# Query and key copies split by piece, and a reordered last batch, in a two-layer transformer kernel

## The diff under test

The copies of q and k become two steps each: the copies of the high piece wait only for that piece, and those of the middle and low pieces each wait for their own. In the last stage (g = 7) the second copy of the input goes to `xa` in place of `x2`, as soon as `xa` has been read; the output product may begin when 16 heads are through, without waiting in the plan for that copy or its bias; and the first tile's base product may be placed ahead of the second tile's gate product. In the plan, transfers are served in the order in which they came. All priorities in `SHIFT` have new values, with two more columns, for the first and the last stage; the loads issued before the plan begins are unchanged. The two tables of numbers (`TRANSFER`, `SHIFT`) are cut here, and so are the places where only `x2` became `sums(g)`.

```diff
+SINGLE = ("route_max", "route_exp", "route_rank", "route_weight", "hwt", "hwt_high", "hwt_low", "x_load", "x2_load")
...
@@ -91,7 +100,7 @@
         steps[(kind, *at)] = (engine, length, after, take, give, landing)
 
     def spread(g, n, u):
-        return ("expand", g, n, u) if g or not u else ("expand_k", g, n)
+        return ("spread_low", g, n, u) if g or not u else ("spread_low_k", g, n)
...
         for n in range(HALVES):
             for u in range(2):
-                add(*(("expand", (g, n, u), "SP") if g or not u else ("expand_k", (g, n), "ACT")), 3.9, [("piece_low", g, 1 if a else n, u), ("st", b, PAIRS * (n + 1) - 1)], landing=2.5)
+                own = (g, n, u) if g or not u else (g, n)
+                queue = "SP" if g or not u else "ACT"
+                kind = "" if g or not u else "_k"
+                add("spread_high" + kind, own, queue, 1.95, [("piece_high", g, 1 if a else n, u),
+                                                             ("st", b, PAIRS * (n + 1) - 1)])
+                add("spread_low" + kind, own, queue, 1.95, [("piece_low", g, 1 if a else n, u), ("spread_high" + kind, *own)])
...
-                add("s_max", (g, h), "DVE", 0.56, [("s", g, h), ("peak_pieces", b, h // GH)])
+                add("s_max", (g, h), "DVE", 0.61, [("s", g, h), ("peak_pieces", b, h // GH)])
...
-        add("x2_load", (g,), "SP", 0.5, [("y_store", b, 1)] if g else [("turn", 0, 1, 1)], landing=4.0)
+        add("x2_load", (g,), "SP", 0.5, [("xt", g, 1)] if g == STAGES - 1 else [("y_store", b, 1)] if g else [("turn", 0, 1, 1)], landing=4.0)
...
         for t in range(NT):
             ends = g == STAGES - 1
-            first = [("at_low", g, 0 if ends else 1), ("x2_load", g)]
+            first, held = [("at_low", g, 0 if ends else 1)], [("x2_load", g)]
             if g % NB == 0:
                 first.append(lows((N_OUT if a else N_B + KC) - 1))
             if not a:
                 add("x2_bias", (g, t), "POOL", 1.28, [("x2_load", g)])
-                first.append(("x2_bias", g, t))
+                held.append(("x2_bias", g, t))
+            first += [("ffn", b, 1, KC)] if ends else held
             for c in range(KC):
                 add("wo", (g, t, c), "PE", 0.69, first if c == 0 else [("wo", g, t, c - 1)] + [("at_low", g, 1)] * (c == KC // 2),
                     take="products" if c == 0 else None)
-            add("wo_out", (g, t), "DVE", 0.69, [("wo", g, t, KC - 1)], give="products")
+            add("wo_out", (g, t), "DVE", 0.69, [("wo", g, t, KC - 1)] + held, give="products")
...
             add("h", (g, t), "PE", 0.97, [("x2t_low", g, t), ("hwt", b), lows(N_GATE - 1)], take="products")
             add("h_out", (g, t), "DVE", 0.65, [("h", g, t)], give="products")
             for c in range(KC + 1):
-                first = [("x2t_low", g, t), ("x2_plus", g, t), lows(N_LOW - 1), ("h", g, 1)]
+                first = [("x2t_low", g, t), lows(N_LOW - 1)] + ([] if ends else [("x2_plus", g, t)]) + ([] if ends and t == 0 else [("h", g, 1)])
                 add("ffn", (g, t, c), "PE", 0.69, (first if c == 0 else [("ffn", g, t, c - 1)]) +
                     ([("hwt_low", g)] if c == KC else []), take="products" if c == 0 else None)
-            add("ffn_out", (g, t), "DVE", 0.69, [("ffn", g, t, KC)], give="products")
+            add("ffn_out", (g, t), "DVE", 0.69, [("ffn", g, t, KC), ("x2_plus", g, t)], give="products")
...
     for k in steps:
-        first, apart = shift.get(k[0], (0.0, 0.0))
-        rank[k] += first + apart * (k[1] if len(k) > 2 else 0)
+        first, apart, begin, end = (*shift.get(k[0], ()), 0, 0, 0, 0)[:4]
+        rank[k] += first
+        if len(k) > 2 or k[0] in SINGLE:
+            rank[k] += apart * k[1] + (begin if k[1] == 0 else end if k[1] == STAGES - 1 else 0)
...
-                    if best is None or rank[k] < best[0]:
-                        best = (rank[k], k)
+                    place = came.get(k, 0.0) if engine == "moves" else rank[k]
+                    if best is None or place < best[0]:
+                        best = (place, k)
...
+                        came[u] = now
     return order, now
 
...
 
+        def sums(g):
+
+            return xa if g == STAGES - 1 else x2
+
+        def x2_landed(g):
+
+            return (S["x2_last"], 16) if g == STAGES - 1 else (S["x2_in"], 16 * (g + 1))
+
...
+
+        def half(n):
+
+            return slice(WIDE * GH * n, WIDE * GH * (n + 1))
 
...
             def x2_load(g):
 
-                if g:
+                if g == STAGES - 1:
+                    sp.wait_ge(S["xt_done"], v_tile(g, 1))
+                elif g:
                     sp.wait_ge(S["y_stored"], 16 * NT * g)
                 else:
                     sp.wait_ge(S["turned"], 2 * NT)
-                sp.dma_start(x2[:, :, :], source(g)).then_inc(S["x2_in"], 16)
+                sp.dma_start(sums(g)[:, :, :], source(g)).then_inc(x2_landed(g)[0], 16)
 
             def y_store(g, t):
                 sp.wait_ge(S["y_ready"], v_tile(g, t))
                 dst = mid if g < NB else out
                 first = g % NB * SEQ + t * P
-                sp.dma_start(dst[first:first + P, :], x2[:, t, :]).then_inc(S["y_stored"], 16)
-
-            def expand(g, n, u):
-
-                sp.wait_ge(S["piece_low"], turn_no(g, NT - 1 if g < NB else n, u))
+                sp.dma_start(dst[first:first + P, :], sums(g)[:, t, :]).then_inc(S["y_stored"], 16)
+
+            def spread(g, n, u, low):
+
+                t = NT - 1 if g < NB else n
                 if g:
                     sp.wait_ge(S["st_done"], NP * (g - 1) + PAIRS * (n + 1))
-                heads = slice(WIDE * GH * n, WIDE * GH * (n + 1))
                 for r, piece in enumerate((PIECES_Q, PIECES_K)[u]):
-                    sp.dma_start((qt, kt)[u][r:FENCE:SLOTS, heads, :], pieces_t[:, u, piece, WIDE * n:WIDE * (n + 1), :])\
+                    if (piece > 0) == low:
+                        sp.wait_ge(S[("piece_high", "piece_mid", "piece_low")[piece]], turn_no(g, t, u))
+                        sp.dma_start((qt, kt)[u][r:FENCE:SLOTS, half(n), :],
+                                     pieces_t[:, u, piece, WIDE * n:WIDE * (n + 1), :]).then_inc(S[f"qk_in{n}"], 16)
+                if g == NB and u == 1 and low:
+                    sp.dma_start(kt[ALIBI:PEAK, half(n), :].bitcast(mybir.dt.uint16), c_none)\
                         .then_inc(S[f"qk_in{n}"], 16)
-                if g == NB and u == 1:
-                    sp.dma_start(kt[ALIBI:PEAK, heads, :].bitcast(mybir.dt.uint16), c_none)\
-                        .then_inc(S[f"qk_in{n}"], 16)
+
+            def spread_high(g, n, u):
+                spread(g, n, u, False)
+
+            def spread_low(g, n, u):
+                spread(g, n, u, True)
 
             sp.dma_start(xa[:, :, :], source(0)).then_inc(S["xa_in"], 16)
             sp.dma_start(nmt_f[:, :], c_ident).then_inc(S["ident_in"], 16)
...
-            def expand_k(g, n):
-
-                act.wait_ge(S["piece_low"], turn_no(g, NT - 1, 1))
-                heads = slice(WIDE * GH * n, WIDE * GH * (n + 1))
+            def spread_k(g, n, low):
+
                 for r, piece in enumerate(PIECES_K):
-                    act.dma_start(kt[r:FENCE:SLOTS, heads, :], pieces_t[:, 1, piece, WIDE * n:WIDE * (n + 1), :])\
-                        .then_inc(S[f"qk_in{n}"], 16)
+                    if (piece > 0) == low:
+                        act.wait_ge(S[("piece_high", "piece_mid", "piece_low")[piece]], turn_no(g, NT - 1, 1))
+                        act.dma_start(kt[r:FENCE:SLOTS, half(n), :],
+                                      pieces_t[:, 1, piece, WIDE * n:WIDE * (n + 1), :]).then_inc(S[f"qk_in{n}"], 16)
+
+            def spread_high_k(g, n):
+                spread_k(g, n, False)
+
+            def spread_low_k(g, n):
+                spread_k(g, n, True)
 
...
             def wo_out(g, t):
                 dve.wait_ge(S["wo_done"], v_tile(g, t))
-                dve.wait_ge(S["x2_in"], 16 * (g + 1))
+                dve.wait_ge(*x2_landed(g))
                 if g >= NB:
                     dve.wait_ge(S["x2_bias"], v_tile(g - NB, t))
-                nc.vector.tensor_tensor(x2[:, t, :], mm_bank(("wo", g, t)), x2[:, t, :], ALU.add)\
+                nc.vector.tensor_tensor(sums(g)[:, t, :], mm_bank(("wo", g, t)), sums(g)[:, t, :], ALU.add)\
                     .then_inc(S["wo_out"], 1)
...
```

More of the change, by code:

```diff
@@ new lines @@
+TRANSFER = dict(w_load=(0.8, 2.4), x_load=(1.5, 2.4), x2_load=(1.5, 2.4), y_store=(0.8, 1.8), spread_high=(1.4, 0.8),
+                spread_low=(1.4, 0.8), spread_high_k=(1.4, 0.8), spread_low_k=(1.4, 0.8))
+SHIFT = dict(at=(-15.9, 0.73, -5.9, -37.5), at_high=(-165.3, -1.33, 0.9, 4.9), at_low=(124.7, -0.02, 5.6, 3.5),
+             exp=(-163.8, 1.16, 0.4), ffn=(22.7, -0.66, -11.3, -2.5), ffn_out=(56.8, 0.73, 0, -1.6),
+             h=(31.8, 0, -22.9, -31.8), h_out=(91, 0, 13.1, -14.2), hwt=(-397.5, -0.14, -12, 22.9),
```

(41 more changed lines are left out.)

## The program it belongs to

```python
x = x + attn_a(layernorm(x))
x = x + ffn(layernorm(x))
x = x + attn_b(layernorm(x))
x = x + ffn(layernorm(x))

def ffn(x):
    result = x @ W_base.T + b_base             # the base product
    probs = softmax(x @ W_gate.T)              # the gate, 8 experts
    top_p, top_i = top_k(probs, 2)
    route_w = one_hot(top_i) weighted by top_p / sum(top_p)
    h = einsum('bnd,erd->bner', x, A) * route_w[..., None]
    return result + einsum('bner,eor->bno', h, B)
```

## Where the time went without the edit

| | |
|---|---|
| median of 3 runs | 525.54 us (525.36 to 529.44) |
| profiled execution | 526.57 us, its span 524.7 us |
| TensorE busy | 474.2 us (90%) |
| VectorE, ScalarE, GpSimd busy | 362.3, 265.3, 270.7 us |
| DMA | 50.58 MB in 42850 packets, mean 96 GB/s |
| granted TensorE clock, mean | 0.961 |
| chain that ended last, share of the span | PE 61%, DVE 15%, DMA 8%, POOL 6%, ACT 5% |

### Profiler output for the unedited kernel

The page is one execution under the profiler, slowest core; times in us unless marked ns, Lnnn a source line. Parts: engine busy times, 40 slices in busy tenths (PEclk is TensorE's granted clock), DMA queues, the critical chain, the costliest instruction groups (busy, mean ns, idle before and its releaser), DMA issues.

```text
span 524.7 us, 11407 instructions
## 1 busy us (share of the span) xinstructions
PE 474.2 (90%) x3784; PEld 347.5 (66%) x3784; DVE 362.3 (69%) x1553; ACT 265.3 (51%) x490; POOL 270.7 (52%) x513
## 2 busy tenths in 40 slices
PE   3992599889999999979999989999999999999766
PEld 1451277557766776768677877788778877676455
DVE  3662677678849998876965896859576866685233
ACT  5574086737752787635534546436444643164320
POOL 4688168727641785337434375358334643463330
PEclk9997599999999999999999999999999999999778
DMA  8929821540057006470325113430433041400101
GB/s 271 171 90 262 195 81 34 151 123 3 3 142 213 11 23 205 144 196 1 96 75 166 41 50 96 132 93 11 134 98 87 25 118 57 128 3 23 62 0 41
DMA packets 42850, 50.58 MB, mean 96 GB/s; under 512 B 6140, under 2 KB 31484, under 8 KB 42748
## 3 DMA queue, kind: packets, MB, share of 16 engines
q1 hardware_dynamic: 39432, 47.89, 32.8%
q10 hardware_dynamic: 3360, 1.97, 1.7%
HBM read 20.08 MB, written 4.19 MB: 46 GB/s over the span
## 4 chain that ended last, share of the span: by engine, by line
PE 61%; DVE 15%; DMA 8%; POOL 6%; ACT 5%; issue 4%; ACTq 1%; POOLq 0%; DVEq 0%
PE ps_mm L638 11%; PE ps_mm L639 10%; PE ps_mm L640 10%; PE ps_pv L747 8%; DVE masked L1154 5%; PE ps_st L721 4%; PE ps_s L703 3%; DMA xa<-x 3%; PE ps_tr L645 3%; PE ps_s L702 3%; DMA qt<-nmt 2%; DMA kt<-pieces_t 2%; PE ps_pv L645 2%; PE ps_st L723 2%; PE ps_mm L791 2%
## 5 line engine op out<-in xcount | busy, mean ns | idle before, releaser
L1154 DVE CUSTOM_DVE_ANT_0 masked<-ps_s,cbf 128x128 f32<-128x128 f32 (+1 forms) x512 | 153.0, 352 | 36.4 <-PE ps_s L703 35.4
L934 ACT ACTIVATE pt<-ps_st 128x768 f32<-128x768 f32 x128 | 103.5, 809 | 65.7 <-PE ps_st L723 48.0
L1055 POOL TENSOR_SCALAR_AFFINE_SELECT pt<-pt 128x512 f32<-128x512 f32 x128 | 82.7, 647 | 104.5 <-ACT pt L934 104.2
L702 PE MATMUL ps_s<-kt,qt 109*128 109x128 bf16 x256 | 54.4, 227 | 15.2 <-DMA kt<-pieces_t 12.5
L703 PE MATMUL ps_s<-kt,qt 109*128 109x256 bf16 x256 | 63.7, 280 | 0.0
L721 PE MATMUL ps_st<-qt,kt 112*128 112x256 bf16 x256 | 57.0, 276 | 5.6 <-DMA qt<-nmt 4.2
L747 PE MATMUL ps_pv<-pt,v 128*17 128x256 f32 (+1 forms) x1024 | 54.7, 331 | 4.7 <-DVE on L1171 2.6
L723 PE MATMUL ps_st<-qt,kt 112*128 112x128 bf16 x256 | 49.0, 218 | 0.0
L638 PE MATMUL ps_mm<-wq_h,xt_h 128*128 128x512 f32 x104 | 48.1, 462 | 0.2 <-issue 0.2
L702 PEld LDWEIGHTS ps_s<-kt,qt 109*128 109x128 bf16 x256 | 24.6, 98 | 35.6 <-issue 21.4
L943 ACT ACTIVATE ot<-ps_pv 128x256 f32<-128x256 f32 x64 | 24.4, 382 | 40.0 <-PE ps_pv L747 39.7
(11 more groups left out here) (134 smaller groups left out, 1160.0 us busy)
## 6 DMA issues: line engine op xcount, KB each, us to landing
qt<-pieces_t SPq DMA_DIRECT2D x96, 128.0 KB
kt<-pieces_t SPq DMA_DIRECT2D x84, 128.0 KB
stage<-wqkv SPq DMA_DIRECT2D x18, 256.0 KB, 3.9
xa<-x SPq DMA_DIRECT2D x4, 512.0 KB, 7.2
stage<-wout SPq DMA_DIRECT2D x8, 256.0 KB, 4.2
x<-x SPq DMA_DIRECT2D x4, 512.0 KB, 4.3
mid<-x SPq DMA_DIRECT2D x8, 256.0 KB, 2.5
xa<-mid SPq DMA_DIRECT2D x4, 512.0 KB, 4.3
```

The source lines that it names most:

```text
L702: pe.matmul(bank[:, 0:P], qt[0:PEAK, h, 0:P], kt[0:PEAK, h, 0:P], start=True, stop=True)
L934: nc.scalar.activation(pt[:, p % PT_RING, :, :], ps_st[:, :].rearrange("p (e f) -> p e f", e=2)[:, :, 0:SEQ + P], ACT.Exp, scale=HD ** -0. ...
L1055: nc.gpsimd.affine_select(out=w, in_=w, compare_op=ALU.is_ge, fill=0.0, base=0, pattern=[[0, 4], [1, P]], channel_multiplier=-1).then_inc( ...
L1154: ins = nc.vector.tensor_tensor_reduce(masked[:, h % 2, part], bank[:, part], cbf[:, 3 * P - keys:3 * P], 1.0, -3.0e38, ALU.add, ALU.max, ...
```

## Measured

The kernel now needs 0.68% more time.

The changed kernel takes 527.6 us (median of 19 runs) against 524.81 us for the kernel before: ratio 1.0068, 95% interval 1.0045 to 1.0091. By that ratio it is slower by about 3.6 us; the two medians differ by 2.8. The profiled execution took 529.43 us, its span 527.7 us.

A forecast was written before the change was run, and what follows sets the result against it. TensorE, busy in 474 of 525 us, was taken as the bound, with time to win only where it idles, at the start and last batch: 525.5 - 2 - 2 - 0.5 = 521 us, between 515.0 and 527.0.

The forecast's parts named there:

- The base product ahead of the second gate: Last stage: fills a gap, routing waits less for it, but both banks are taken until its sum is out; counted 0.
- one 0.69 us step: Last stage: the wait before the second base product may begin, one step like the 0.69 us subtraction.
- The start: First scores wait 12.47 us for k; high copies issued some 4 us earlier, about half of it expected: -2 us.
- The rival that the forecast named: Start: second half's high copies delay first half's low ones, scores 3 us later; with new waits, about 528 us; no separate chance.
- the earlier issue: Start: the high copies of k issued some 4 us earlier, before the low piece; about half expected as gain.
- The output product from 16 heads on: Last batch: first two chunks done in earlier gaps, about 1.0 us, plus perhaps 1 us of clock: -2 us.
- its first 1.0 us: Last batch: third and fourth output chunks begin at 497.47, data ready at 496.47; about 1.0 us goes.
- The other 1 us, a clock that stays up: Last heads: six passes fill idle time where the mean clock is 0.84; staying up longer, perhaps 1 us more.
- The new order of everything else: Whole kernel: the order of all other work is drawn anew; -0.5 us, some microseconds of doubt either way.
- such waits between stages: Between stages: the case to the other side has the new order open waits of 2 us, not covered by the tail's gain.
- the two steps of 2 us: Start (earlier high copies of k) and last batch (earlier output product), each forecast as -2 us.

## Review

### Why the prediction was wrong

The main cause, outright: the change holds a gain of about 2.6 us and two losses of about 2.7 and 3.1 us (each known to some 2 us), both from the order in which the plan puts steps on an engine: the first tile's base product ahead of the second tile's gate product on TensorE, and the third sequence's norm statistics ahead of the score maxima on VectorE. With both orders mended the changed kernel took 0.9951 of the time before; as given it takes 1.0068.

- **The base product ahead of the second gate, counted as 0: mis-sized, and the failed step of the tail.** The forecast named the mechanism, both banks taken until the first sum is out, and priced it as one 0.69 us step against what the routing wins. With this order put back alone the time fell from 1.0068 to 1.0016 of the kernel before; with this order put alone into the kernel before it rose to 1.0044. What was left out is the clock. The early product empties the gap behind the gate: TensorE waits 3.51 us for the routing with nothing that it may start, falls to half clock, and runs the last passes at 0.43 us instead of 0.23. Of the 4.57 us added behind the routing, 0.88 are the bank and 3.7 the clock. The routing's earlier end gives back 1.4 us: it ends 16.43 us after the first sum of the output product begins, before it was 17.83. The 4.57 us are of one execution; in the four other traces with this order of the tail the stretch grew by 3.1 to 4.4 us. With a third bank for the second tile's base product, and that product in the routing's gap, the kernel took 0.9946 of the time before.

The Trainium skill's page "TensorE: Matmul & The Clock Gate" (section "Wait — 56ns, not 53.3ns?") gives 426.7 ns from start to start for matmuls of 512 columns at the lower clock and 215.7 ns at the full one. This trace agrees on the first (0.43 us); at full clock its passes take 0.23 to 0.24 us, and the sums here go by these.

- **The start, forecast as -2 us: the step failed, in two ways.** First, the scores come no earlier. From the end of k's high piece to the first scores it took 18.4 us in both traces with the start before (38.05 to 56.42 us, 39.72 to 58.10) and 16.6 to 20.3 us, mean 18.4, in the six with the changed start; the 0.6 us between the two profiles compared lies within this spread. The rival that the forecast named is there: the high copies of the second half are issued ahead of the first half's low ones, whose last leaves at about 48.0 us and not at 46.1. That this is what spends the earlier issue is argued; no run changed it alone. The early copies do matter within the new order: with all copies held until the low piece, in all stages, the kernel took 1.0264 of the time before. Second, what the forecast did not see is VectorE's order: its statistics of the third sequence stand ahead of the score maxima and wait until 58.7 us for a load, and TensorE waits 4.39 us after two heads. With those statistics moved behind the fourth head alone, the kernel took 1.0008 of the time before.

The Trainium skill's page "DMA: Bandwidth & Descriptors" (section "Issuing engines are not separate DMA queues") says that DMAs issued by different engines run on the same 16 DMA engines and interleave. The trace agrees: the first copies of k are issued on ScalarE's queue from 39.23 us, while SyncE's queue issues the loads and the copies of q, in a window where the 16 engines are at a share of 1.05, and the load that SyncE issues at 47.91 us takes 10.8 us, against a median of 3.8 us for loads of that size from `mid` in the same trace.

- **The output product from 16 heads on, forecast as -2 us: not shown, and its first 1.0 us was the clock of one execution.** In the two profiles compared it looks like a gain: the third chunk begins 496.36 - 492.73 = 3.63 us after the end of the last heads' product, before it was 497.47 - 492.20 = 5.27. But the passes that follow run at half clock here and ran at full clock before, so the first sum begins only 0.8 us earlier by the same measure. And the 5.27 us were those of an execution whose first two chunks ran at half clock. In the trace of the kernel before with only its base product moved, which ran them at full clock, the third chunk began 0.06 us after its data and the first sum 5.35 us after the last heads' product; in the seven traces with the early chunks that is 5.34 to 6.59 us. The early chunks leave TensorE idle for 1.41 us before the third one, and in five of the seven the passes behind it run at half clock. The other 1 us, a clock that stays up, is not shown either: the same trace of the old order had 1.00 in 482 to 495 us. With the base product put back, the whole tail from the last heads' product to the last sum took 28.7 us (27.6 with the statistics moved as well) and 30.1 us before; the low clock of that one profile, 6.99 us in place of 5.35 up to the first sum, can account for much of the difference.

- **The new order of everything else, forecast as -0.5 us with some microseconds of doubt: the doubt was in place, the figure was not.** The statistics ahead of the score maxima are part of this new order, so the 3.1 us lost by them belong here; the forecast looked for such waits between stages. Between the start and the tail no new wait of that size appears. The remaining gain is seen behind the first scores: with the statistics moved behind the fourth head, the first sum of the output product begins 58.0 and 57.6 us after them in two traces, with the order before 61.0 and 61.2, and TensorE's mean clock in that stretch is 0.94 and 0.96 in place of 0.91 and 0.90. What in the new order brings this stays open. From there to the last stage the executions of the changed order differ by up to 4.4 us, so the parts can't be added up from single traces.

The range of 515 to 527 us missed the 527.6 us by a little, and the direction was wrong. That the kernel with both orders mended gains 2.6 of the 4.5 us forecast is in the main luck: neither of the two steps of 2 us is seen in the traces.

### What to carry to other kernels

Work moved earlier into one gap leaves the next gap empty: ask what the engine may start in that next gap, which buffers are then free, and at which clock it will leave it. In an order fixed in advance, one step that waits for a late load holds all that stands behind it on its engine; look for steps whose input is a transfer issued into full queues, and put them behind work that is ready. Before a wait in a trace is priced as a gain, look at the clock of that execution: the 1.0 us by which the output product's third chunk began late was there at half clock and gone at full clock. When two small losses and a gain lie in one change, undo each alone and then both, for each alone looks like the whole cause.

### What the runs showed that I had not expected

- A clock gap at the end of the program is dear: in the profiled run of the changed kernel 4.44 us of idle time (3.51 and 0.93) was followed by nearly all of the last 18 passes at 0.43 us, to the end of the kernel, 3.7 us lost.
- The start differs between executions with the same order of copies: in three traces whose plans are the same up to the tail, the first scores began at 55.81, 58.37 and 60.58 us. In the second the copies of k were issued at 39.01 us, no later than in the first (39.23), and landed 2.6 us later; in the third they were issued only at 43.20 us. One trace's start is therefore no measure of a gain of 2 us; the repeated runs are.
